# Last MoE layer: row gathers four pairs ahead of the transposes in place of eight

**Profiler page.** One profiled execution on the slowest core, in us unless ns is written; L12 is line 12 of the kernel. 1 busy time (PEld: TensorE's weight loads), 2 busy tenths in 40 slices (PEclk: granted clock), 3 DMA queues, 4 the chain that ended last, 5 costly groups with the idle time before them and its releaser, 6 DMA issues.

```text
span 1006.2 us, 18340 instructions
## 1 busy us (share of the span) xinstructions
PE 615.1 (61%) x5190; PEld 489.9 (49%) x5190; DVE 761.9 (76%) x2368; ACT 521.2 (52%) x1173; POOL 527.7 (52%) x555
## 2 busy tenths in 40 slices
PE   7104861479860168344589993477877269998600
PEld 7003651158760146244489982244546259897400
DVE  6886886898998857578668874699998868687622
ACT  3711432866643023145089983477875158898400
POOL 0005757488300077373377774756402177777775
PEclk9999985799965579755599996589997569999955
DMA  9611432100002024222023331211101023333432
GB/s 294 188 41 31 99 80 52 32 4 1 2 12 73 1 66 98 69 74 71 19 77 95 95 65 53 53 32 40 35 22 32 22 50 90 83 98 87 111 81 73
DMA packets 81455, 65.42 MB, mean 65 GB/s; under 512 B 10505, under 2 KB 73098, under 8 KB 81362
## 3 DMA queue, kind: packets, MB, share of 16 engines
q1 hardware_dynamic: 67858, 36.70, 12.4%
q0 software_dynamic: 13504, 27.56, 12.3%
HBM read 38.53 MB, written 25.69 MB: 64 GB/s over the span
## 4 chain that ended last, share of the span: by engine, by line
DVE 20%; PE 19%; POOL 19%; issue 9%; DMA 4%; ACT 3%; DVEq 0%; POOLq 0%; ACTq 0%
POOL turned L1281 10%; POOL rt L1304 7%; PE bank L771 4%; DMA turned<-xrows_moe,token 3%; PE bank L752 2%; DVE rt L940 2%; PE bank L754 2%; PE bank L772 2%; PE bank L753 2%; DVE arena L2045 1%; POOL ytok_loop L1304 1%; DVE arena L2038 1%; PE bank L1814 1%; PE bank L736 1%; DVE x L1192 1%
## 5 line engine op out<-in xcount | busy, mean ns | idle before, releaser
L1281 POOL DMA_INDIRECT turned<-xrows_moe,token x227 | 241.4, 1064 | 274.1 <-DVE token L1044 206.1
L1304 POOL DMA_INDIRECT rt<-y_moe,slot_i x176 | 176.1, 1000 | 102.4 <-issue 49.1
L1125 DVE TENSOR_TENSOR turned<-turned 128x1024 bf16<-128x1024 f32 (+1 forms) x116 | 123.4, 1064 | 60.1 <-ACT turned L832 55.2
L827 ACT ACTIVATE turned<-bank,b1T 128x256 f32<-128x256 f32 (+1 forms) x388 | 130.7, 432 | 38.3 <-PE bank L754 38.2
L752 PE MATMUL bank<-rt,w1h 128*128 128x128 bf16 (+1 forms) x544 | 134.7, 253 | 11.6 <-DVE rt L1119 5.9
L753 PE MATMUL bank<-rt,w1h 128*128 128x128 bf16 (+1 forms) x544 | 133.3, 250 | 0.0
L754 PE MATMUL bank<-rt,w1l 128*128 128x128 bf16 (+1 forms) x544 | 133.1, 250 | 0.0
L771 PE MATMUL bank<-w_1s,turned 128*128 x596 | 108.1, 275 | 5.3 <-DVE arena L1149 5.1
L1192 DVE SCALAR_TENSOR_TENSOR x<-rt,small,x 128x128 f32<-128x128 f32 x176 | 56.4, 347 | 65.6 <-DMA rt<-y_moe,slot_i 65.2
L772 PE MATMUL bank<-w_1s,turned 128*128 x596 | 103.7, 220 | 0.0
L818 ACT ACTIVATE turned<-bank 128x512 f32<-128x512 f32 x40 | 23.9, 597 | 140.4 <-issue 85.1
(11 more groups left out here) (334 smaller groups left out, 1739.4 us busy)
## 6 DMA issues: line engine op xcount, KB each, us to landing
y_moe<-arena SPq DMA_DIRECT2D x116, 128.0 KB, 2.0
xrows_moe<-xn SPq DMA_DIRECT2D x8, 512.0 KB, 3.2
turned<-xrows_moe,token POOLq DMA_INDIRECT x227
rt<-y_moe,slot_i POOLq DMA_INDIRECT x176, 2.5
x<-in_x SPq DMA_DIRECT2D x4, 512.0 KB, 5.8
arena<-in_w SPq DMA_DIRECT2D x1, 2048.0 KB, 9.8
xn<-in_w SPq DMA_DIRECT2D x8, 256.0 KB, 4.6
xrows_moe<-arena SPq DMA_DIRECT2D x4, 512.0 KB, 3.2
```

Source lines behind the costliest of these rows:

```text
L827: last = nc.scalar.activation(s["h32"][:, t % 2, o:o + width], bank[1 + 2 * (t % 2) + u // 2][:, at:at + width], ACT.Gelu, bias=b1T[:, ds( ...
L1125: nc.vector.tensor_tensor(s["hl16"][:, k % 4], s["h32"][:, r], s["hh"][:, k % 4], ALU.subtract)\
L1281: nc.gpsimd.indirect_dma_start(out=s["xs"][:, 2 * (t % BODY) + j], out_offset=None, in_=s["xdram"], in_offset=bass.IndirectOffsetOnAxis(ap ...
L1304: nc.gpsimd.indirect_dma_start(out=brought_to(s, n), out_offset=None, in_=s["ydram"][0:P * UNITS] if s["halves"] == 2 and at < PART else s ...
```

**Timings so far.**

| | before |
|---|---|
| median of 3 runs | 1007.52 us |
| the profiled execution's own time | 1008.04 us |
| its span | 1006.2 us |
| mean granted TensorE clock | 0.813 |
| busy: PE, DVE, ACT, POOL | 615.1, 761.9, 521.2, 527.7 us |
| L1281, gathers of token rows, all layers | 227, 241.4 us, mean 1064 ns |
| L1304, fetches of result rows, all layers | 176, 176.1 us, mean 1000 ns |

**Computes.**

```python
def _L1_ffn_ref(x, Wr, W1, b1, W2, b2):
    E, D, MULT, K = (8, 128, 4, 2)
    probs = jax.nn.softmax(jnp.einsum('bsd,ed->bse', x, Wr), axis=-1)
    topv, topi = jax.lax.top_k(probs, K)
    combine = jnp.sum(topv[..., None] * jax.nn.one_hot(topi, E, dtype=x.dtype), axis=2)
    def body(acc, params):
        w1, bb1, w2, bb2, ce = params
        h = jax.nn.gelu(jnp.einsum('bsd,dh->bsh', x, w1) + bb1, approximate=False)
        y = jnp.einsum('bsh,hd->bsd', h, w2) + bb2
        return (acc + ce[..., None] * y, None)
...
    x = x + 0.5 * _L0_ffn_ref(_layernorm(x, axis=-1), ...)
    x = x + _L0_attn_ref(_layernorm(x, axis=-1), ...)
    x = x + 0.5 * _L0_ffn_ref(_layernorm(x, axis=-1), ...)
    x = x + 0.5 * _L1_ffn_ref(_layernorm(x, axis=-1), ...)
    x = x + _L1_attn_ref(_layernorm(x, axis=-1), ...)
    x = x + 0.5 * _L1_ffn_ref(_layernorm(x, axis=-1), ...)
```

**Modification.**

`ahead` of the last layer is 4 in place of 8 (`BODY`). It is read at one place in GpSimd's program. The ring of eight pairs for the gathered rows stays.

```diff
-        moe6 = moe("moe6", None, 3, **W1, order=by_half, lg=lg_row, halves=2, ahead=BODY, amid=amid)
+        moe6 = moe("moe6", None, 3, **W1, order=by_half, lg=lg_row, halves=2, ahead=4, amid=amid)
```

**Effect.** Run time stayed within half a per cent, up by 0.39%.

The changed kernel takes 1013.0 us in the median of 33 runs (1009.1 to 1018.4), the kernel before 1009.0 us in 33 runs beside it (1004.0 to 1013.7). The ratio is 1.0039, with a 95% interval of 1.0026 to 1.0052: 3.9 us slower, between 2.6 and 5.2. The change is slower by a little, within 1%. The 3 runs ahead of the prediction put the kernel before at 1007.52 us; its 33 runs put it 1.5 us higher, at 1009.0.

The account below looks back on a forecast made before the run. The prediction took GpSimd's queue of indirect DMAs to bound the kernel from the last layer's first gather to the last result row. It added a 3.5 us delay to 1007.5 us, giving 1011.0 us, range 1005.5 to 1015.5.

Parts of the forecast that it names:

- GpSimd bounds the last layer to its end: First gather to last result row: an idle microsecond in GpSimd's queue moves the end by about one.
- Nothing gives it back: From pair 32 to the last fetch of result rows: GpSimd's 3.5 us delay stays and all fetches shift.
- no slowdown: Rival: if the shifted phase spares ten issues overlapping VectorE's work 0.35 us each, 3.5 us return, giving 1007.5 us.
- No stall of TensorE in front of pair 32: Before pair 32: gathers four pairs ahead have 11.4 us against about 7 us needed, so no new starvation.
- The stalls forecast behind it: From pair 32 on: TensorE starves for rows as before at pairs 37 to 39, some 3.5 us earlier in the work.
- the delay at pair 32: Gathers of pair 32: started at 894.65, now released by pair 28's transposes and started at 898.2, 3.5 us later.
- from pair 20: From pair 20 TensorE slows to 3.2 to 3.9 us a pair, and the old gathers run further ahead.

**Why the prediction was right.**

A pair is two tiles of 128 token rows. For each pair GpSimd issues two gathers of token rows, TensorE transposes them, and VectorE copies the transposes; from pair 32 on GpSimd also issues two fetches of result rows a pair.

**GpSimd bounds the last layer to its end.** The prediction took a microsecond of idle time in GpSimd's queue for about a microsecond of the kernel. That holds. With the gathers held back by TensorE's transposes of four pairs before in place of eight, the kernel is 3.9 us slower (2.6 to 5.2). In its trace GpSimd idles 20.9 us between the end of pair 19's gather and the last gather, against 16.1 us before, and the way from the layer's first gather to its last fetch of result rows grows from 193.79 to 198.67 us. Seven writes to a spare tile, put in front of pair 27 of the kernel before with its waits as they were, opened a gap 4.0 us wider in the queue: that made the way 4.3 us longer and the kernel 0.36% slower.

**The main cause: the waits in front of pairs 20 to 26.** By VectorE's copies TensorE needs 3.2 to 3.9 us for each of pairs 14 to 21, more than GpSimd's two gathers, and in the kernel before GpSimd used that to run further ahead. Pair 19 helped: it is a single tile and cost GpSimd one issue, so from the gather of pair 19 to the first of pair 20 it took 1.24 us. Four pairs back takes this lead away. The loss can be put there or taken away: with four back in pairs 18 to 33 and eight elsewhere the kernel took 1011.1 us against 1007.9 (ratio 1.0039), the whole loss; with eight back in these pairs and four elsewhere it took 1008.8 us against 1008.8 (ratio 0.9986, at most 1.0001), no loss.

**"Nothing gives it back."** Right to about 1 us. In the stretch where GpSimd issues gathers and fetches of results by turns, a pair costs it four issues, about 5.7 us, twice what TensorE needs; the delay of pair 32, 4.6 us, is 4.9 us at the last fetch. In a second trace of the changed kernel 4.4 us became 3.2. No wait differs there: the fetches behind the last gather are issued back to back in every trace, and only the lengths of single issues vary. Of the 4.8 us of added idle time the long issues between pair 20 and the last gather returned 0.6 us (59.7 us of busy time before, 59.2 after), not the 3.5 us that would have been needed for no slowdown.

**No stall of TensorE in front of pair 32.** Right: its transposes are on time to 0.3 us up to pair 33, with rows asked for up to 4.7 us later. The stalls forecast behind it came at pairs 36 to 39, 3 to 4.5 us late. They are no cause: the idle work in GpSimd's queue made the same pairs late, by 2 to 3.1 us, with the old lead.

**The term that was mis-sized** is the delay at pair 32, 3.5 us in the prediction and 4.6 us measured. It was worked out at pair 32, from the transposes of pair 28, and the trace shows no wait there. The last wait is in front of pair 26. Before, that pair was gathered at 877.73 us, while the transposes of pair 22, which it now has to wait for, ended at 881.53; GpSimd starts 0.27 us behind such an end, so 4.1 us. From there to pair 32 GpSimd's two issues take as long as TensorE's pair, 2.8 against 2.85 us. So the place alone makes 0.2 us of the difference: at pair 32 the same working gives 3.9 us. The prediction came to 3.5 because it put the end of pair 28's transposes 0.8 us ahead of their copy, and it was 0.46 us ahead (898.24 us). The rest of the 4.6 us was in no term of the sum: TensorE ran 0.2 us later than before, counted from the first gather, and the issues from pair 26 to 32 took 0.4 us longer. The prediction also let TensorE slow down "from pair 20"; its slow pairs were 14 to 21, and the gathers of pair 20 are the first that wait for them.

The total was still near, 3.5 us forecast and 3.9 us measured, inside the interval. An interval of 2.6 to 5.2 us can't tell 3.5 from 4.6, so this agreement confirms the queue and not the size of the term. The time itself, 1013.0 against 1011.0 us, was further off, for the most part because the kernel before, taken as 1007.5, is 1009.0 us in 33 runs.

**What is not settled.** Run-to-run scatter is larger than the effect: the kernel before ranges over 9.7 us in its 33 runs. Two traces of the changed kernel differ by 1.65 us from first gather to last fetch. With four back in pairs 18 to 26 alone the time was only 0.18% above before (0.02 to 0.34), while the trace, of the slowest of its twelve executions, has the full 4.95 us; six more runs of the change gave 0.77% (0.50 to 1.04), while their trace has 3.2 us. Neither interval holds 0.39%, though each overlaps that of the change (0.26 to 0.52). The mean granted clock was lower in these six runs (0.8115 on average) than in the runs of the kernel before beside them (0.8136); no run tests whether that made them longer. A cause outside the last layer's queue was neither seen nor excluded.

**What to carry to other kernels.**

An engine that issues DMAs back to back to the end of the kernel can be the critical path, as here, even when each of its DMAs is far ahead of its reader. A tighter limit on how far it may run ahead then costs about its largest lead over the new release, once: 4.1 us by that reading here, 4.0 to 4.3 us in the traces. To find it, lay the old issue times beside the new release times over the whole stage, and take the maximum. A lead that looks useless where both engines keep the same pace was spent later here, where each pair costs the issuer twice as much.

**What the runs showed of the hardware.**

An indirect DMA of 128 rows keeps GpSimd busy for 0.94 us, with 0.30 us to the next, whether it gathers or fetches; 142 of them stand in the last layer. The Trainium skill, "DMA: Bandwidth & Descriptors", section "SWDGE vs HWDGE vs iDMA", says that a core of GpSimd computes the descriptor bytes of such a DMA in software; the 0.94 us on the POOL row agree with work on that engine, though no run here looks inside it.

Some of these issues take 1.2 to 1.9 us, and the traces say when. Here is VectorE in the kernel before, with its subtraction of two SBUF tiles (L1125), and then GpSimd at the same times; between them a fetch starts at 897.50 and takes 1.32 us.

```profile
862.72 1.23 DVE L1125 TENSOR_TENSOR turned<-turned 128x1024 bf16<-128x1024 f32 x1 [0.81 <-ACT turned L832]
...
896.77 1.23 DVE L1125 TENSOR_TENSOR turned<-turned 128x1024 bf16<-128x1024 f32 x1 [0.53 <-ACT turned L832]
```

```profile
863.16 1.61 POOL L1281 DMA_INDIRECT turned<-xrows_moe,token  x1 [0.30 <-issue]
...
899.12 0.94 POOL L1304 DMA_INDIRECT rt<-y_moe,slot_i  x1 [0.30 <-issue]
```

The fetch at 897.50 starts 0.50 us before the subtraction ends at 898.00, and takes 0.38 us more than 0.94; the gather at 863.16 starts 0.79 us before 863.95 and takes 0.67 us more. Of the 98 indirect DMAs from 822 us to 960 us in the kernel before, 39 start within such a subtraction, and 34 of them take over 1.1 us; none of the other 59 does. So a GpSimd DMA that starts during this VectorE operation is held up until about its end. The Trainium skill, "SBUF — State Buffer", section "SBUF: two separate sides", describes an exclusive lock on a pair of SBUF ports that VectorE and GpSimd share, which a VectorE operation with two SBUF inputs can hold against a GpSimd operation that reads SBUF. The trace agrees in kind, with 0.38 and 0.67 us of delay, if reading the row numbers (`token`, `slot_i`) makes the DMA such an operation; no run here tests that. The overlap costs up to 0.96 us an issue, and which issues it meets shifts with the queue.
